# Denominators of chunked linear attention as 128 by 64 different numbers instead of 128 by 512 numbers that stand there eight times

### What is the reference?

```python
def _L0_attn_ref(x, Wq, Wk, Wv, Wp, bp):          # x is already layer-normalised
    q, k, v = x @ Wq.T, x @ Wk.T, x @ Wv.T
    phi_q = jax.nn.elu(split_heads(q)) + 1.0
    phi_k = jax.nn.elu(split_heads(k)) + 1.0
    vh = split_heads(v)
    ...
    A = jnp.einsum('bhncd,bhnsd->bhncs', phi_q, phi_k)
    A = jnp.where(mask, A, 0.0)                    # causal inside a chunk
    num = jnp.einsum('bhncs,bhnse->bhnce', A, vh) + jnp.einsum('bhncd,bhnde->bhnce', phi_q, S_prev)
    den = A.sum(-1) + jnp.einsum('bhncd,bhnd->bhnc', phi_q, Z_prev) + EPS
    y = num / den[..., None]                       # one denominator per head and token
    return y @ Wp.T + bp
def _L0_ffn_ref(x, weight):
    xq = _quantize_activations(x @ H)              # H: Hadamard; 4 bits, one scale per token
    wq = _ternary_quantize_ste(weight)
    return jnp.einsum('bsi,oi->bso', xq, wq)
out = x + _L0_attn_ref(xn, ...) + _L0_ffn_ref(xn, weight)
```

### What was edited?

Before, one matmul for each of the four feature blocks multiplies 512 columns of `qz` by every fourth column of the head-block matrix, so that 32 output rows hold four heads' denominators, each eight times. After, a group's 512 columns are cut in eight segments of 64, and each segment has a selector matrix of its own that puts a head's sum into one of the eight rows; eight matmuls accumulate in the same 64 PSUM columns. ScalarE's eviction and VectorE's reciprocal then work on 128 by 64 numbers, and the store writes 128 pieces of 64 numbers into the same DRAM layout. The broadcast loads are unchanged. GpSimd fills the selectors once, at the start.

```diff
+DEN_PARTS = HEAD_DIM // HPB
+DEN_COLS = GROUP // DEN_PARTS
...
-        DEN_REP = HEAD_DIM // HPB
-        den = sb("den", [P, GROUP], F32)
+        den_sel = sb("den_sel", [P, DEN_PARTS * HEAD_DIM], F32)
+        den = sb("den", [P, DEN_COLS], F32)
...
-                sp.dma_start(den_rows, den[0:P:DEN_REP, :]).then_inc(inv_stored, 16)
+                sp.dma_start(den_rows.rearrange("r (s n) -> (r s) n", s=DEN_PARTS), den[:]).then_inc(inv_stored, 16)
...
+            pool.memset(den_sel[:], 0.0).then_inc(sel_ready, 1)
...
+                pool.wait_ge(sel_ready, 1 + h)
+                first_col = h * DEN_PARTS
+                pool.memset(den_sel[rows, first_col:first_col + (DEN_PARTS - 1) * (HEAD_DIM + 1) + 1:HEAD_DIM + 1],
+                            1.0).then_inc(sel_ready, 1)
...
-                        act.activation(den[:], ps_y[1][:], ACT.Identity, bias=eps_scaled[:, 0:1]).then_inc(den_ready, 1)
+                        act.activation(den[:], ps_y[1][:, 0:DEN_COLS], ACT.Identity, bias=eps_scaled[:, 0:1]).then_inc(den_ready, 1)
...
-                    for m in range(KC):
-                        mm = pe.matmul(ps_y[1][m * HEAD_DIM:(m + 1) * HEAD_DIM, :], head_block[:, 0:P:HPB],
-                                       qz[:, m, :], start=True, stop=True, skip_group_check=True)
+                        pe.wait_ge(sel_ready, 1 + HPB)
+                    for s in range(DEN_PARTS):
+                        for m in range(KC):
+                            mm = pe.matmul(ps_y[1][m * HEAD_DIM:(m + 1) * HEAD_DIM, 0:DEN_COLS],
+                                           den_sel[:, s * HEAD_DIM:(s + 1) * HEAD_DIM],
+                                           qz[:, m, s * DEN_COLS:(s + 1) * DEN_COLS],
+                                           start=(s == 0), stop=(s == DEN_PARTS - 1), skip_group_check=True)
                     mm.then_inc(den_full, 1)
```

More of the change, by code:

```diff
@@ L182, in layer_kernel @@
         const_pool, const_dve = sem("const_pool"), sem("const_dve")
+        sel_ready = sem("sel_ready")
         w_abs_done, w_max_done, w_scales = sem("w_abs_done"), sem("w_max_done"), sem("w_scales")
@@ L318, in _ @@
                 pool.memset(head_block[rows, rows], 1.0).then_inc(const_pool, 1)
+                pool.wait_ge(sel_ready, 1 + h)
+                first_col = h * DEN_PARTS
+                pool.memset(den_sel[rows, first_col:first_col + (DEN_PARTS - 1) * (HEAD_DIM + 1) + 1:HEAD_DIM + 1],
+                            1.0).then_inc(sel_ready, 1)
             pool.wait_ge(const_pool, 5 + HPB)
+            pool.wait_ge(sel_ready, 1 + HPB)
             pool.affine_select(out=causal[:], in_=ones[:], compare_op=ALU.is_ge, fill=0.0, base=0,
```

### What does the profiler show before the change?

One profiled execution on the slowest core, in us unless ns is written; L12 is line 12 of the kernel. 1 busy time (PEld: TensorE's weight loads), 2 busy tenths in 40 slices (PEclk: granted clock), 3 DMA queues, 4 the chain that ended last, 5 costly groups with the idle time before them and its releaser, 6 DMA issues.

```text
span 2252.0 us, 56672 instructions
## 1 busy us (share of the span) xinstructions
PE 2160.3 (96%) x20818; PEld 1255.2 (56%) x20818; DVE 1865.1 (83%) x3146; ACT 1229.9 (55%) x2103; POOL 1384.2 (61%) x1245
## 2 busy tenths in 40 slices
PE   5999999999999999999999999999999999999998
PEld 3555555555555555555555555555555555555554
DVE  7878888888888888888888888788888888888886
ACT  4556545556555565555565455555555654555653
POOL 4656566665566565666655665656666556756556
PEclk8999999999999999999999999999999999999999
DMA  3343224442234432244422344422444223444223
GB/s 118 95 114 79 71 76 112 112 112 68 60 97 112 112 90 73 62 112 112 112 75 62 87 112 112 104 63 60 111 112 112 75 65 84 112 112 108 67 58 106
DMA packets 166794, 208.35 MB, mean 93 GB/s; under 512 B 15984, under 2 KB 114416, under 8 KB 166768
## 3 DMA queue, kind: packets, MB, share of 16 engines
q1 hardware_dynamic: 166768, 208.01, 35.2%
HBM read 72.68 MB, written 34.60 MB: 48 GB/s over the span
## 4 chain that ended last, share of the span: by engine, by line
PE 58%; DVE 21%; SPq 9%; issue 4%; DMA 4%; ACT 3%; DVEq 0%; POOL 0%; POOLq 0%
PE ps_p L827 15%; PE ps_o L827 15%; SPq L277 9%; DVE phi_q L660 8%; PE ps_y L998 6%; PE ps_p L933 6%; PE ps_o L977 5%; PE ps_y L992 5%; DVE z_cum L680 4%; DMA q_stack<-xn 3%; DVE z_cum L669 3%; PE ps_t L792 3%; DVE a_sb L723 2%; PE ps_t L882 2%; PE ps_kv L957 2%
## 5 line engine op out<-in xcount | busy, mean ns | idle before, releaser
L378 POOL TENSOR_TENSOR k_lo<-phi_k,k_hi 128x512 f16<-128x512 f32 x128 | 166.1, 1298 | 357.7 <-ACT k_hi L466 357.7
L723 DVE TENSOR_TENSOR a_sb<-ps_p,causal 128x512 f32<-128x512 f32 x512 | 325.7, 682 | 40.6 <-PE ps_p L933 40.1
L392 POOL TENSOR_TENSOR y_lo<-y_sb,y_hi 128x512 f16<-128x512 f32 x128 | 148.4, 1160 | 320.4 <-ACT y_hi L529 320.4
L478 ACT ACTIVATE phi_e<-ps_p,g_neg 128x512 f32<-128x512 f32 x256 | 175.4, 685 | 215.1 <-PE ps_p L827 215.1
L669 DVE TENSOR_TENSOR_SCAN z_cum<-phi_k,z_carry 128x512 f32<-128x512 f32 x128 | 236.8, 1850 | 8.1 <-DVE phi_k L660 0.5
L378 POOL TENSOR_TENSOR xn<-phi_q,xn 128x512 f16<-128x512 f32 x128 | 164.9, 1289 | 125.2 <-ACT xn L466 125.2
L933 PE MATMUL ps_p<-q_stack,k_stack 96*128 96x128 f16 x2048 | 180.4, 221 | 52.5 <-DMA q_stack<-xn 35.2
L660 DVE SCALAR_TENSOR_TENSOR phi_k<-phi_e,phi_scale,phi_z 128x512 f32<-128x512 f32 x128 | 99.1, 774 | 124.7 <-ACT phi_e L483 124.7
L539 ACT ACTIVATE qt<-ps_t 128x512 f16<-128x512 f16 x128 | 75.7, 592 | 231.6 <-PE ps_t L947 231.5
L480 ACT ACTIVATE phi_z<-ps_p,phi_scale,g_qk 128x512 f32<-128x512 f32 x256 | 197.4, 771 | 0.0
L827 PE MATMUL ps_p<-xt_hi,wk_hi 128*128 128x512 f16 x512 | 194.8, 380 | 2.0 <-DVE wp_lo L631 2.0
(11 more groups left out here) (172 smaller groups left out, 5431.0 us busy)
## 6 DMA issues: line engine op xcount, KB each, us to landing
q_stack<-xn SPq DMA_DIRECT2D x384, 128.0 KB, 2.4
x_in<-in_L_attn_x_dram SPq DMA_DIRECT2D x32, 1024.0 KB, 7.9
k_stack<-k_hi SPq DMA_DIRECT2D x256, 128.0 KB, 2.4
z_cum<-den_rows SPq DMA_DIRECT2D x128, 256.0 KB, 4.9
out_dram<-xb SPq DMA_DIRECT2D x32, 1024.0 KB, 4.4
k_stack<-k_lo SPq DMA_DIRECT2D x128, 128.0 KB, 2.4
q_stack<-in_L_attn_Wq_dram SPq DMA_DIRECT2D x1, 1024.0 KB, 7.4
q_stack<-in_L_attn_Wk_dram SPq DMA_DIRECT2D x1, 1024.0 KB, 9.6
```

What stands on the lines that cost most here:

```text
L378: pool.tensor_tensor(lo[:, m, :], phi[:, m, :], hi[:, m, :], ALU.subtract).then_inc(lo_ready, 1)
L392: pool.tensor_tensor(y_lo[:, j % 2, :], y_sb[:, 0, :], y_hi[:, j % 2, :], ALU.subtract).then_inc(ylo_ready, 1)
L478: act.activation(phi_e[:, m % 2, :], ps_p[m % 2][:], ACT.Relu, scale=g_neg[:, w:w + 1]).then_inc(parts, 1)
L723: dve.tensor_tensor(a_sb[:, m, :].rearrange("p (h n) -> p h n", h=HPB), ps_p[m % 2][:].rearrange("p (h n) -> p h n", h=HPB), causal[:, :]. ...
```

### How fast was the old version?

| | before |
|---|---|
| time, median of 3 runs | 2257.92 us (2255.67 to 2261.26) |
| the profiled execution: its time, its span | 2253.84 us, 2252.0 us |
| busy TensorE (PE) / VectorE (DVE) / GpSimd (POOL) / ScalarE (ACT) | 96% / 83% / 61% / 55% of the span |
| chain that ended last, by engine | PE 58%, DVE 21%, SyncE's queue (SPq) 9%, issue 4%, DMA 4%, ACT 3% |
| that chain, the lines outside PE | SPq L277 (stacking DMAs) 9%, DVE `phi_q` 8%, `z_cum` 4% + 3%, DMA `q_stack` 3% |
| granted TensorE clock | 0.995 of full speed |

### Faster or slower?

About level: a run takes 0.38% more time than it did.

After the change the kernel takes 2266.95 us (median of 7 runs, 2263.08 to 2268.80), beside 2257.44 us for the kernel before: a ratio of 1.0038, 95% interval 1.0026 to 1.0049. It is slower by about 9.5 us. The profiled execution has a span of 2264.6 us, 12.6 us more than that of before.

A forecast was written before the change was run, and what follows sets the result against it. SyncE's twelve q_stack copies were taken to bound the stretch before the scores, TensorE the tile loop. Removed 0, added 0 to 6 us, likeliest no measurable change: 2258 us, between 2249 and 2268 us.

The forecast's parts named there:

- The gain that was expected not to show: VectorE's reciprocal loses about 2.9 us in each of 32 groups, 93 us busy time; off the chain, so 0 removed.
- The price of the short matmuls: On TensorE before the scores, 64 matmuls of 64 columns take 1.1 to 1.8 us, at most 0.7 us more.
- The named way to a slowdown: TensorE's short matmuls cost 45 ns each, 2.9 us, overrunning idle time by 0.7 us: 2280 us; any slowdown had chance 0.17.
- The price of the store: The denominators' store in 256-byte pieces may land a little later; the division hardly waits for it, 1.0 us in all.
- The idle time as free room: TensorE's mean wait of 1.1 us before the scores takes in the short matmuls' extra time, at most 0.7 us.
- added 0 to 0.2 us a group, 0 to 6 us in all: Time added to the path in groups where TensorE's idle time before the scores is shorter than the mean.

### Why the prediction missed the slowdown, point by point

**The main cause.** The new store writes 128 pieces of 256 bytes directly behind the last of the twelve copies into `q_stack`, for which the score matmuls wait and with which the stage ends. That copy now lands 2.44 us behind its issue, not 2.33, so the scores start later and TensorE idles 1.20 us before them, not 1.07. That alone costs 0.12 us a group, 3.5 us over the 29 middle groups of 32. Behind the longer idle time the granted TensorE clock falls from 2.4 to 1.2 GHz more often, and each fall costs 1.65 us: six falls in these 29 groups after the change, one before, which is 8.3 us between the two profiled executions. That of before was one of the quicker executions; between the medians the clock costs some 5 us, an estimate from the granted clocks of all executions, of a measured loss of 9.5 us (2257.44 to 2266.95 us, ratio 1.0038, 1.0026 to 1.0049). The kernel before with nothing but the small pieces took 2265.74 us, ratio 1.0036; the changed kernel with 16 whole rows stored took 2260.72 us, ratio 1.0007 (0.9997 to 1.0018).

**The gain that was expected not to show: right.** The prediction said that about 93 us of VectorE's time would go without moving the end, because SyncE's chain of copies and not the reciprocal ends the stage. The reciprocal fell from 3.35 to 0.54 us, 90 us in all, and came back as waiting: VectorE's wait for the Hadamard eviction rose from 31.2 to 119.6 us, that for scores from 40.1 to 65.3 us.

**The price of the short matmuls: right, at its low end.** It was estimated at 1.1 to 1.8 us for 64 instructions of 64 columns, from the equal column count; they took 1.10 us, the old eight 1.09. The named way to a slowdown, 45 ns for each short matmul, did not come about: 1.10 us / 64 is 17 ns. The 45 ns and the upper 1.8 us were worked out from no row.

**The price of the store: the step that failed.** The prediction asked only who waits for the store. It found that the division hardly does, and priced the small pieces at nothing; the store itself indeed lands after 1.8 us as before, and the division waits 0.6 us in the whole span, not 1.0. What it did not ask is what the store shares with the work just ahead of it. The packets show it: in one group, between 1.8 and 2.0 us behind the issue of the last copy, 30 packets of that copy started beside 35 of 256 bytes, where before 20 started beside 3 of 2048 bytes, and none of the copy's after them. In the median of the 29 middle groups the store's first packet starts 1.82 us behind the copy's issue, not 2.00, and the copy's last packet ends at 2.10 us, not 2.03. The Trainium skill, DMA: Bandwidth & Descriptors, section "Two DMAs through the same engine are not ordered", says that descriptors of one queue start in order but are pipelined; the overlap of the two transfers' packets agrees. In its section "Why small descriptors are slow (HBM only)" the Trainium skill gives each packet a fixed overhead, 27% for a descriptor of 256 bytes. The trace agrees in direction: the store's 128 packets take 18 ns each, 2.31 us of the DMA engines' time, where its 16 packets of before took 105 ns each in the mean, 1.67 us. How this delays the copy ahead of it is not shown in detail, and no run here separates the number of pieces from their size.

**The idle time as free room: also wrong.** The prediction took TensorE's 1.1 us before the scores as room that costs nothing and only asked whether new matmuls fit. The room costs time by itself: with four idle-filling matmuls the changed kernel took 2254.75 us, 12.2 us less, with full clock in all 29 middle groups and an idle time of 0.34 us. A group still took 68.66 us there, so it is the idle time and not the group's length that brings the falls. The Trainium skill, TensorE: Matmul & The Clock Gate, section "What's actually happening", says that the clock is gated by how busy TensorE has been recently; the half clock that begins 1.9 to 2.2 us after the idle stretch, and its absence where that stretch was filled, agree.

**The sum.** The term "added 0 to 0.2 us a group, 0 to 6 us in all" held for the delay itself (0.12 us, 3.5 us over the middle groups) but for another reason than given: it was meant for groups with a short idle time, not for a later copy. The term for the lost clock, some 5 us between the medians, was missing. So 2258 us was forecast as the likeliest and 2266.95 measured, with the direction missed. That the measured time lies inside the range of 2249 to 2268 us is luck, since nothing in the forecast stood for the later copy or for the clock.

**What stays open.** Why the clock falls in one group and not in the next: after the change the idle time was 1.17 to 1.22 us in the six groups with a fall and 1.13 to 1.25 us in the others. The falls come at nearly even distances, in groups 5, 10, 14, 19, 24 and 29 after the change and in groups 17, 23 and 29 with 16 whole rows stored, so the length of one idle time does not decide it; what does is not shown. The kernel before scattered between 2250.73 and 2264.44 us in 29 runs, and its granted clock with it, 0.997 and 0.991; the falls themselves were counted in one execution of each kernel. Holding the store back until the last copy has landed was not tried.

### What carries over to other kernels?

Before calling a DMA free because nobody waits for it, look at which transfer is in flight when it is issued: if that one is on the chain, the number and size of the new packets count. Where TensorE waits on the chain, look at the granted clock in the stretch behind the wait, group by group; a slightly longer wait can cost as much behind it as in it, and here even matmuls without a use, put into the wait, paid for themselves. Work taken from an engine that does not set the end of the stage turns into waiting.

### What did the runs show of the hardware that was not expected?

- An idle time longer by 0.13 us (1.07 to 1.20 us) came with six falls to half clock in 29 groups instead of one, each worth 1.65 us, in one profiled execution of each kernel; 1.11 us came with three, 1.18 us with six, and 0.34 us with none. Over all executions the mean granted clock was 0.9936 before, 0.9911 after and 0.9962 with the idle time filled.
- 64 float32 matmul instructions of 64 columns with 32 output rows took 1.10 us, like 8 of 512 columns with 1.09 us: the shorter pieces cost nothing here.
- The same 32 KB stored as 128 packets of 256 bytes took 2.31 us of the DMA engines' time, as 16 of 2048 bytes 1.67 us; the store landed after 1.8 us either way, but the copy ahead of it landed 0.11 us later.
- The reciprocal over an eighth of the columns took 0.54 us against 3.35 us, which is 16%, not 12.5%.
